# Multiplying a tile of zeros in TensorE's waits

### What is the reference?

```python
def attn(x):                       # x: [2, 1024, 128], 16 heads of 8
    h = rmsnorm(x, norm_w)
    q, k, v = (split_heads(h @ W) for W in (Wq, Wk, Wv))
    q_phi, k_phi = taylor_feature_map(q @ Wqf), taylor_feature_map(k @ Wkf)
    lin = linear_attention_causal(q_phi, k_phi, v)      # chunks of 128, carried state
    win = sliding_window_attention(q, k, v)             # this token and 64 before
    return x + concat([lin, win], -1) @ Wout

def ffn(x):                        # E, F, K = 8, 256, 2
    topv, topi = top_k(x @ Wgate + bgate, 2)
    combine = sum(one_hot(topi, 8) * softmax(topv)[..., None], -2)
    z = (x @ W1 + b1) * (x @ W2 + b2)                   # per expert
    g = z @ Wg + bg
    y = (g * sigmoid(g) * (z @ Wl + bl)) @ W3 + b3
    return einsum("bse,bseh->bsh", combine, y)

x = x + attn(layernorm(x))
out = x + ffn(layernorm(x))
```

### Which lines change?

VectorE writes a tile of zeros first of all. TensorE multiplies it by itself, with a number of calls and a number of columns given for each place, into a PSUM bank that holds nothing at those times: 18 calls of 512 columns ahead of the first transposes and 4 behind them; calls of 128 or 512 columns behind the router steps of the last two chunks (`BETWEEN`, by chunk and unit); 30 of 512 in front of the wait for the expert weights; and 6 of 128 in the step that begins with the first products of expert tile 0. The zeros' results are read by nothing.

```diff
--- before.py
+++ after.py
@@ -238,6 +238,7 @@
         res = [ks_[:].rearrange("p a w h t -> p (a w h t)").bitcast(F32)[:, 2048 * k:2048 * (k + 1)].rearrange("p (c d) -> p c d", c=NC) for k in range(2)]
 
         ps = ctx.enter_context(nc.psum_tensor("ps", [128, 8, 512], F32))
+        still = sb("still", [128, 512], BF16)
 
 
         SQ, ST, A, OUT0, OUT1, PHI, KV, TR = range(8)
@@ -245,6 +246,7 @@
         i_in, n_in, w_in, f_in, c_in, r_in, s_in = (sem(n) for n in ("i_in", "n_in", "w_in", "f_in", "c_in", "r_in", "s_in"))
         x_in = [sem(f"x_in{g}") for g in range(NG)]
         zeroed = sem("zeroed")
+        still_ready = sem("still_ready")
         wstep, wstep_c = sem("wstep"), sem("wstep_c")
 
         mv_ready, ve_ready, pow_ready, rb_ready, h_ready = (sem(n) for n in ("mv_ready", "ve_ready", "pow_ready", "rb_ready", "h_ready"))
@@ -281,6 +283,8 @@
         res_in = [sem(f"res_in{g}") for g in range(NG)]
         res_sum, out_sum = sem("res_sum"), sem("out_sum")
 
+        BETWEEN = (((12, 128), (12, 128), (6, 512), (7, 512)), ((0, 0), (6, 128), (6, 512), (0, 0)))
+
         TX, X2, X1, G, L, Y = SQ, ST, A, (OUT0, OUT1), (KV, TR), PHI
 
 
@@ -474,6 +478,11 @@
         def _(pe):
             mm = nc.tensor.matmul
 
+            def keep_running(times, cols):
+
+                for _ in range(times):
+                    mm(ps[:, PHI, 0:cols], still[:, 0:128], still[:, 0:cols], start=True, stop=True)
+
             def weights_folded():
                 pe.wait_ge(f_in, 16 * N_F)
                 mm(ps[:, KV, 0:D], wfeat[:, 0, :], wfeat[:, 1, :], start=True, stop=True).then_inc(wstep, 1)
@@ -513,8 +522,11 @@
                     mm(ps[:, bank, 2 * D:3 * D], hT[:, lo:lo + CH], wkv[:, 1, :],
                        start=True, stop=True).then_inc(kv_proj, 1)
 
+            pe.wait_ge(still_ready, 1)
+            keep_running(18, 512)
             pe.wait_ge(i_in, 16)
             transposes(0)
+            keep_running(4, 512)
 
             for g in range(NG):
                 group(g, g == NG - 1)
@@ -688,10 +700,12 @@
             for c in range(NC, NC + 2):
                 for u in range(UNITS):
                     post(c, u, c % 2)
+                    keep_running(*BETWEEN[c - NC][u])
 
 
             pe.wait_ge(x1_ready, NC)
             pe.wait_ge(r_count, NC)
+            keep_running(30, 512)
             pe.wait_ge(e_in, 16 * N_E)
 
             def flat(ap):
@@ -700,6 +714,8 @@
             def step(j, k, turn, expert):
                 on = lambda d: 0 <= j + d < NT
                 half = lambda h: slice(h * 128, (h + 1) * 128)
+                if j == -1:
+                    keep_running(6, 128)
                 if on(1):
                     q = (k + 1) % 2
                     w = w12[:, j + 1, :] if j + 1 < E else wb12[:, (k + 1) % 4, :]
@@ -878,6 +894,7 @@
         @block.vector
         def _(dve):
             v = nc.vector
+            v.memset(still[:], 0.0).then_inc(still_ready, 1)
             v.memset(hT[:, 0:WINDOW], 0.0).then_inc(settled, 1)
 
             var = mv[:, :, 1]
```

### Where does the old version spend its time?

The page is one execution under the profiler, slowest core; times in us unless marked ns, Lnnn a source line. Parts: engine busy times, 40 slices in busy tenths (PEclk is TensorE's granted clock), DMA queues, the critical chain, the costliest instruction groups (busy, mean ns, idle before and its releaser), DMA issues. The chain is left out here.

```text
span 429.1 us, 15287 instructions
## 1 busy us (share of the span) xinstructions
PE 371.5 (87%) x5351; PEld 308.5 (72%) x5351; DVE 278.2 (65%) x1189; ACT 210.8 (49%) x546; POOL 210.9 (49%) x336
## 2 busy tenths in 40 slices
PE   1778799999999999999999983199999999999920
PEld 0355577777777777777777762099999999999920
DVE  4656555778887888889888766535555555555515
ACT  0566455456464655554554651055555555555410
POOL 5372544336653565654556435203456665665610
PEclk9999999999999999999999995569999999999975
DMA  7647878656455764433334000122343333333018
GB/s 207 169 122 172 169 220 100 160 155 171 99 155 162 177 132 120 103 98 72 74 73 95 10 17 28 48 70 67 126 138 112 121 125 127 113 121 136 18 54 242
DMA packets 92077, 50.18 MB, mean 117 GB/s; under 512 B 56986, under 2 KB 86332, under 8 KB 92002
## 3 DMA queue, kind: packets, MB, share of 16 engines
q1 hardware_dynamic: 89010, 44.48, 40.0%
q0 software_dynamic: 2272, 4.46, 3.2%
q10 hardware_dynamic: 720, 0.26, 0.2%
HBM read 29.53 MB, written 11.98 MB: 97 GB/s over the span
## 5 line engine op out<-in xcount | busy, mean ns | idle before, releaser
L1299 POOL TENSOR_SCALAR_AFFINE_SELECT amat<-amat 128x512 f32<-128x512 f32 x64 | 40.8, 637 | 93.6 <-ACT amat L812 93.3
L1329 POOL DMA_INDIRECT results<-qas,mrowid x39 | 38.2, 979 | 69.3 <-ACT qas L868 69.3
L824 ACT ACTIVATE pmat<-ps 128x512 f32<-128x512 f32 x64 | 38.2, 597 | 57.3 <-PE ps L647 57.2
L1093 DVE TENSOR_REDUCE mrow<-ps 128x4 f32<-128x512 f32 x64 | 43.8, 685 | 33.3 <-PE ps L590 32.3
L1182 DVE SCALAR_TENSOR_TENSOR qas<-ps,bcol,qas 128x128 f32<-128x128 f32 x78 | 26.6, 350 | 36.0 <-ACT qas L874 23.6
L812 ACT ACTIVATE amat<-ps 128x512 f32<-128x512 f32 x64 | 38.2, 597 | 21.0 <-PE ps L602 18.3
L856 ACT ACTIVATE qas<-ps,bcol 128x128 f32<-128x128 f32 x78 | 24.4, 363 | 40.0 <-PE ps L712 40.0
L1192 DVE SCALAR_TENSOR_TENSOR qas<-ps,bcol,qas 128x128 f32<-128x128 f32 x78 | 23.8, 346 | 28.2 <-ACT qas L856 20.8
L647 PE MATMUL ps<-identb,mneg 128*128 128x128 bf16 x512 | 39.2, 219 | 0.0
L1260 POOL DMA_INDIRECT routed<-routed_row,slot x32 | 32.6, 1018 | 13.5 <-issue 5.8
L1254 POOL TENSOR_TENSOR phik<-u_tok 128x128 f32<-128x128 f32 (+3 forms) x112 | 33.3, 327 | 1.8 <-DVE u_tok L920 1.8
(11 more groups left out here) (169 smaller groups left out, 900.2 us busy)
## 6 DMA issues: line engine op xcount, KB each, us to landing
kv_tok<-w SPq DMA_DIRECT2D x31, 256.0 KB
qa_parts<-wgl SPq DMA_DIRECT2D x12, 256.0 KB, 3.1
ks<-k_parts SPq DMA_DIRECT2D x32, 96.0 KB
qas<-qa_parts SPq DMA_DIRECT2D x32, 96.0 KB
xin<-routed SPq DMA_DIRECT2D x39, 72.0 KB, 1.9
ks<-k_parts SPq DMA_DIRECT2D x32, 64.0 KB
qas<-qa_parts SPq DMA_DIRECT2D x32, 64.0 KB
w<-in_W SPq DMA_DIRECT2D x2, 1024.0 KB, 6.2
```

What stands on the lines that cost most here:

```text
L824: a_(pmat[:, u % 2].rearrange("p g t -> p (g t)"), ps[:, ST, :], ACT.Exp).then_inc(exp_done, 1)
L1093: v.tensor_reduce(mrow[:], ps[:, SQ, :].rearrange("p (a k) -> p a k", k=CH), AX.X, ALU.max).then_inc(max_done, 1)
L1299: q.affine_select(out=amat[:, u % 2], in_=amat[:, u % 2], compare_op=ALU.is_ge, fill=0.0, base=0, pattern=[[0, 4], [1, CH]], channel_multi ...
L1329: q.indirect_dma_start(results, bass.IndirectOffsetOnAxis(mrowid[:, m:m + 1], 0), yw[:, m, :], None, bounds_check=RESULTS - 1, oob_is_err= ...
```

### How long did it take before?

| | us |
|---|---|
| median of three runs | 432.28 |
| the profiled execution | 430.78 |
| its span in the profile | 429.1 |
| TensorE matmuls busy | 371.5 (87%) |
| VectorE busy | 278.2 (65%) |
| ScalarE busy | 210.8 (49%) |
| GpSimd busy | 210.9 (49%) |

### Did it help?

The kernel now needs 1.5% less time.

The changed kernel takes 425.57 us, the median of four runs (425.35 to 426.38), beside 432.19 us for the kernel before (430.95 to 432.8): 0.9854 of its time, 95% interval 0.9828 to 0.9879. The profiled execution took 425.35 us with a span of 423.6 us, 5.5 us less than the span before.

A forecast was written before the change was run, and what follows sets the result against it. TensorE was taken to bound the attention loop and expert stage, waiting for others between them and at the start. Start 2.2, router steps 0.5 and experts 3.7 sum to 6.4 us saved: 425.9 us, range 423.0 to 429.3.

The forecast's parts named there:

- Start: First transposes and first two projections: at the high clock they save 0.5, 0.95 and about 0.8 us, so about 2.2 us.
- nothing running beside these calls mattered to the first writes: Kernel start: the first writes wait for nothing that runs beside the transposes and projections, so about 2.2 us is gained.
- Router steps: After the attention loop: three cold steps on the chain save about 0.8 us, less overrun of perhaps 0.3 us: 0.5 us.
- The allowance of 0.3 us for overrun: Router steps: zeros are sized near the waits, so some overrun gives back perhaps 0.3 us.
- 30 zeros: Ahead of expert tile 0: 30 zeros of 512 columns take about 6.4 us at the high clock, fitting the 8.43 us wait.
- The route to a slower kernel: Clock falls in router steps; 30 zeros take nearly 13 us, shorter ones overrun, start gains nothing: about 436 us; slower: 0.04.
- First expert tiles: From the first expert transpose to the projections at 286.33: 9.0 us becomes about 5.3 us at full speed, 3.7 us gained.
- TensorE stays the bound behind, so it is kept: Behind the first expert tiles: TensorE still bounds the kernel, so the 3.7 us gained there is kept.

### Why was the prediction right?

Predicted were 425.9 us; measured were 425.57 us, 432.19 us before. The mechanism was the forecast one: the zeros multiply nothing that is needed, and they keep TensorE's granted clock at its high level in places where its own work is sparse, so that the calls behind them take little more than half the time. The granted clock between 260 and 265 us went from 0.50 to 1.00, and the first four products of an expert tile from 1.23 to 0.71 us. That it is the clock and not another timing follows from runs that left out one place each. With the zeros between the router steps alone the clock fell in the 8.5 us of idleness behind them, the products took 1.22 us again and no gain could be seen in the time (432.04 us, 1.0007 of before). With 9 instead of 18 calls in front, the first transposes took 1.08 us again and the first write of the parts came 0.76 us later than with 18. No run left out only the 4 calls behind the first transposes or only the 6 in front of tile 0's products, so what these few give is not shown.

Point by point:

- **Start, 2.2 us foreseen, 1.96 us measured.** The transposes and two projections gave what was read from the rows: the small product that starts the folding of the third weight came 2.30 us sooner (14.08 instead of 16.38 us). The mask that VectorE puts on it came only 1.96 us sooner (15.02 instead of 16.98 us). The attention loop passed this lead on whole: 1.97 us at its end; with the start's zeros alone the kernel took 429.1 us, 0.9942 of before. What was missing went to VectorE. The prediction held that nothing running beside these calls mattered to the first writes; VectorE's statistics and scaling of the other groups did, since they stand ahead of the mask in its row and do not shorten with TensorE's clock. With the fold moved forward the kernel took 423.7 us, 3.2 us less than the changed kernel beside it (426.91 us). So that step was too generous by 0.2 us.
- **Router steps, 0.5 us foreseen, 0.71 us measured.** The allowance of 0.3 us for overrun was not needed: at the high clock the calls end 0.46 to 0.84 us ahead of what TensorE waits for at five places, and at the sixth right with it.
- **30 zeros, about 6.4 us foreseen, 6.63 us measured.** They fit into the wait for tile 0 with 1.13 us to spare. The route to a slower kernel was partly real: with the zeros between the router steps left out, the 30 began at the low clock, took 8.77 us and held tile 0 back by 1.2 us (427.62 us). The change avoids that by its smaller bursts, and even then it would have gained.
- **First expert tiles, 3.7 us foreseen, 3.35 us measured.** From the first transpose to the third set of first products (the prediction called it the second tile's) it took 5.65 us and not 5.3 us. Two of the sets took 0.68 and 0.71 us instead of 0.61 us, and the hand-offs to ScalarE and VectorE do not shrink with TensorE's clock: the second set waits 0.80 us for VectorE, where it waited 0.65 us.
- **"TensorE stays the bound behind, so it is kept": this step failed, by 0.8 us.** The lead shrank from 6.15 us at tile 2 to 5.35 us at tile 4. About 0.5 us of this is SyncE's. It issues eight writes of padding in one row, 8.03 us, ahead of the load of tile 4. That row begins right behind the issues of the first tiles' loads and not when TensorE is done, and its steps are SyncE's own (each write takes 1.1 us, of which the issue is 0.33 us and most of the rest the loading of its row number and the work on registers), so it does not shorten. Before, the load of tile 4 was issued at 286.35 us for a transpose at 290.91 us; after, at 283.64 us for one that came at 285.56 us, having waited for it. With only tile 4's load moved ahead the wait went to tile 5 (0.49 us); with the writes spread between the loads it was gone, tile 4 came 0.52 us sooner behind tile 2's products, and the last output products started 0.4 us sooner. The other 0.3 us were lost one step earlier, between the first products of tiles 2 and 3 (3.51 us where it took 3.24 us). Spreading the writes left them lost, and no run isolates their cause. Behind tile 4 another 0.3 us went, also not traced to a cause.

The three terms of the sum, 6.4 us as foreseen, measured 1.96 + 0.71 + 3.35 = 6.02 us. At the last output products 5.03 us of lead were left, and the profiled spans differ by 5.5 us. The medians differ by 6.6 us, because the kernel before varies: its 11 to 29 runs beside each group of experiments have medians of 431.72 to 433.45 us, and the profiled one, with 430.78 us, was among the shorter. So the closeness of 425.9 to 425.57 us is partly luck. It owes something to two errors that cancel, a give-back that was not foreseen and a sum that was taken from a median 1.5 us above the profiled run. And the changed kernel itself, timed again later, took 426.91 us beside 432.1 us before, a gain of 5.2 us (0.9886) where the first timing gave 6.6 us (0.9854).

### What carries over to other kernels?

Where TensorE's clock falls in a wait, the cost is paid behind the wait, in the first calls of the next stage (here 1.23 us instead of 0.61 us for the same four); read it as the ratio of the same call early and late. Fill the wait with work whose length at the low clock fits as well, or see to it that the clock is still high when that work begins. Small bursts in short waits gained only 0.5 us by themselves here, and they are still what makes the long burst cheap. When a stage becomes faster, look for the row that does not speed up with it (here VectorE's work ahead of the mask and the eight issues on SyncE), because that is where the gain stops.

### What was not expected of the hardware?

- **The rise at the start comes at different times.** The same 18 calls took 5.52 us in one execution and 7.02 us in another. With 0.45 us for a slow call (9 in 4.02 us) and 0.22 us for a fast one (30 in 6.63 us), that is about 7 and about 13 slow calls (an estimate from these three numbers). Without the start's zeros the rise falls onto real work: the third projection took 1.12 us in two executions and 2.08 us in a third, whose first write then came 1.5 us later (24.95 instead of 23.41 us). In such an execution the start's zeros would be worth about 3.5 us and not 2 us; whether this is a part of why the kernel before varies is not shown. The Trainium skill, page "TensorE: Matmul & The Clock Gate", section "What's actually happening", says that the number of slow calls at a kernel's start differs from run to run; these traces agree.
- **The profile's granted clock shows 1.00 in the first microseconds of the kernel before**, where the calls' own durations (2.07 against 1.12 us) show the low level. At the start, go by durations.
- **The attention loop does not always take the same time.** From the second group's transposes to the last chunk's it takes 237.2 us in eight profiled executions (before and after among them) and 238.8 to 239.2 us in four (the table load moved, that with tile 4's load, 9 calls in front, and the changed kernel's own second profile), so it belongs to no kernel. With the fold moved forward it is 237.8 us, and with the spread writes beside it 238.2 us. In the one with both moves TensorE waits 0.96 and 0.44 us at the third chunk, whose loads SyncE starts at 60.26 us instead of 59.11 us. Single issues on SyncE ahead of it are longer than others of their kind, such as 3.93 us for six loads that take 2.48 us elsewhere. What makes an issue long stays open. It is why differences below 1 us were read from stages and not from medians.
